# The last two batch tiles gathered by quarters, and the rests of the table splits kept in PSUM

## The diff under test

Two things change together. In the splits, the first subtraction writes its rest to PSUM (two halves, whose banks are later those of the dot products and the tower), and ScalarE's second cast and VectorE's second subtraction read it there; before, the rest was written back over the table in SBUF. And the last two tiles, not only the last, are laid out and gathered by quarters; the next-to-last tile has four hot fields in place of five, so one more gather, and its first six dot steps come one period earlier, between its own gathers.

```diff
 def hots(t, n_tiles):
-    return 0 if t == n_tiles - 1 else HOT
+    if t == n_tiles - 1:
+        return 0
+    return LAST_SINGLES if t >= n_tiles - BY_QUARTERS else HOT   
...
+    elif t == n_tiles - 2:
+        order = ("c0 d0 f l0 d1 1.0 d2 1.1 l1 c1 d3 1.2 d4 1.3 l2 d5 c2 d6 l3 d7 2.0 2.1 c3 d0+ c4 d1+ "
+                 "c5 d2+ d3+ c6 d4+ c7 d5+")
     elif t == n_tiles - 1:
-        order = ("c0 d0 f s d1 1.0 d2 1.1 c1 d3 1.2 d4 1.3 d5 d6 2.0 c2 d7 2.1 c3 f+ d0+ 1.0+ 1.1+ "
-                 "d1+ c4 1.2+ 1.3+ d2+ c5 d3+ d4+ c6 d5+ c7")
+        order = ("c0 d6 f s d7 1.0 1.1 c1 d0+ 1.2 1.3 d1+ 2.0 c2 2.1 c3 f+ d2+ 1.0+ 1.1+ d3+ "
+                 "c4 1.2+ 1.3+ c5 d4+ d5+ c6 c7")
...
+        with ExitStack() as early:
+            rest_ps = [early.enter_context(nc.psum_tensor(f"rest_ps{u}", [P, VH, D], F32)) for u in range(2)]
...
 # VectorE, split(j)
                     dve.wait_ge(parts_made_act, 4 * j + 1 + u)
-                    dve.tensor_tensor(x, x, part(0, j)[u], ALU.subtract).then_inc(parts_made_dve, 1)
-                for u, x in enumerate(halves_of):
+                    if j:
+                        dve.wait_ge(parts_made_dve, 4 * (j - 1) + 3 + u)
+                    dve.tensor_tensor(rest_ps[u][0:VP], x, part(0, j)[u], ALU.subtract).then_inc(parts_made_dve, 1)
+                for u in range(2):
                     dve.wait_ge(parts_made_act, 4 * j + 3 + u)
-                    dve.tensor_tensor(part(2, j)[u], x, part(1, j)[u], ALU.subtract).then_inc(parts_made_dve, 1)
+                    dve.tensor_tensor(part(2, j)[u], rest_ps[u][0:VP], part(1, j)[u], ALU.subtract).then_inc(parts_made_dve, 1)
...
 # ScalarE, split(j)
-                    act.copy(part(1, j)[u], x).then_inc(parts_made_act, 1)
+                    act.copy(part(1, j)[u], rest_ps[u][0:VP]).then_inc(parts_made_act, 1)
```

More of the change, by code:

```diff
@@ L26 @@
 QUARTERS = 4
+BY_QUARTERS = 2
 MAX_PIECE = 2048
@@ L61, in schedule @@
         order = "d0 c0 d1 l0 d2 c1 d3 l1 d4 c2 d5 c3 l2 d6 c4 l3 d7 c5 c6 l4 c7"
-    elif t < n_tiles - 1:
+    elif t < n_tiles - BY_QUARTERS:
         order = ("c0 d0 f l0 c1 d1 1.0 1.1 d2 c2 l1 d3 c3 1.2 1.3 d4 c4 l2 d5 c5 2.0 2.1 d6 "
@@ L76, in units @@
 def units(t, n_tiles, n_fields):
-    last = t == n_tiles - 1
+    last = t >= n_tiles - BY_QUARTERS
     begin = LAST_SINGLES if last else hots(t, n_tiles)
@@ L138, in lay_out_ids @@
     gathered = of_tile.copy()
-    gathered[-1, :, LAST_SINGLES:] = in_quarters(of_tile[-1, :, LAST_SINGLES:])
+    for t in range(-BY_QUARTERS, 0):
+        gathered[t, :, LAST_SINGLES:] = in_quarters(of_tile[t, :, LAST_SINGLES:])
     gathered = gathered.transpose(1, 0, 2).reshape(-1, P)
@@ L196, in uses_until @@
     def uses_until(t, quarter):
-        many = UNITS if t < TILES - 1 else UNITS // QUARTERS * (quarter + 1)
+        many = UNITS if t < TILES - BY_QUARTERS else UNITS // QUARTERS * (quarter + 1)
         return 1 + max(use_no[use] for use in uses if use[0] == t and (use[1] in "ls" or use[2] < many))
@@ L444, in dots @@
                 quarter = k * QUARTERS * DG // SQ
-                if k == 0 or n == TILES - 1 and k * DG % (SQ // QUARTERS) == 0:
+                if k == 0 or n >= TILES - BY_QUARTERS and k * DG % (SQ // QUARTERS) == 0:
                     for moved in ring_moved:
@@ L552, in move_turned @@
                 samples, slots, fields_in = slice(0, P), singles(t, TILES, N), 1
-            elif t < TILES - 1:
+            elif t < TILES - BY_QUARTERS:
                 samples, slots, fields_in = slice(0, P), units_of[t][k], 1
@@ L638, in _ @@
                         dve.wait_ge(ids_landed[1], 16)
-                        dve.tensor_tensor(ids_all[:, 1:TILES - 1, :], ids_all[:, 1:TILES - 1, :], starts_of(TILES - 2, 0), ALU.add).then_inc(rows_known, 1)
-                        dve.tensor_tensor(ids_all[:, TILES - 1:, :], ids_all[:, TILES - 1:, :], starts_of(1, 1), ALU.add).then_inc(rows_known, 1)
+                        dve.tensor_tensor(ids_all[:, 1:TILES - BY_QUARTERS, :], ids_all[:, 1:TILES - BY_QUARTERS, :], starts_of(TILES - 1 - BY_QUARTERS, 0), ALU.add).then_inc(rows_known, 1)
+                        dve.tensor_tensor(ids_all[:, TILES - BY_QUARTERS:, :], ids_all[:, TILES - BY_QUARTERS:, :], starts_of(BY_QUARTERS, 1), ALU.add).then_inc(rows_known, 1)
                     if kind == "l" and (t + 1, k) in one_hots:
```

## The program it belongs to

```python
# 32 tables of 1000, 1250 or 12500 rows x 256, 2048 samples, all float32
e = jnp.stack([tbl_f[ids[:, f]] for f in range(32)], axis=1)     # [2048, 32, 256]
z = jnp.einsum('bnd,bmd->bnm', e, e)[:, iu, ju]                  # pairs i < j
h = jnp.concatenate([z.reshape(2048, -1), dense_ctx], axis=1)    # [2048, 512]
h = jnp.maximum(h @ W_top1 + b_top1, 0.0)                        # 512 -> 512
h = jnp.maximum(h @ W_top2 + b_top2, 0.0)                        # 512 -> 256
y = h @ W_top3                                                   # 256 -> 1
```

## Where the time went without the edit

| | |
|---|---|
| median of 3 executions | 579.29 us (577.61 to 580.04) |
| profiled execution, its span | 578.68 us, 576.6 us |
| PE busy | 526.1 us (91%) |
| GpSimd busy | 417.1 us (72%), of which L394: 430 gathers, 416.4 us, mean 968 ns |
| L412 turning on PE: idle before it that a gather's DMA ended | 27.4 us over the span, 19.9 us of it in the first 62 us |
| L583 second subtraction, VectorE | 10 of 125x1024, mean 1241 ns |
| L580 first subtraction, VectorE | 10 of 125x1024, mean 1221 ns |
| L436 lookup matmuls, PE | 48 for one field of one tile, 2.68 us in the chain at 501.67 us |

### One profiled run, no edit

How to read it: one execution, slowest core, us unless ns; L and a number is a source line. 1 busy time by engine, 2 the same in 40 slices (tenths; PEclk the granted TensorE clock), 3 DMA queues, 4 the chain that set the end, 5 groups by cost and what they waited for, 6 DMA issues and landing times.

```text
span 576.6 us, 31631 instructions
## 1 busy us (share of the span) xinstructions
PE 526.1 (91%) x13371; PEld 488.4 (85%) x13371; DVE 291.0 (50%) x913; ACT 160.5 (28%) x324; POOL 417.1 (72%) x437
## 2 busy tenths in 40 slices
PE   0666999999999999999999999999999999999877
PEld 0556889999899999999999989899999989898766
DVE  2887464463646546464644546364464646223212
ACT  3553222222222222222222222222222222222221
POOL 6878777777777777777777777777777777777720
PEclk9986999999999999999999999999999999999998
DMA  8995343434334343434444443444444334333310
GB/s 199 274 281 161 106 134 109 134 111 131 112 111 134 105 138 106 138 106 113 131 114 130 111 132 107 114 130 114 129 116 129 112 108 112 108 111 105 109 44 2
DMA packets 31280, 71.64 MB, mean 124 GB/s; under 512 B 10888, under 2 KB 12191, under 8 KB 31139
## 3 DMA queue, kind: packets, MB, share of 16 engines
q0 software_dynamic: 20640, 56.39, 35.0%
q1 hardware_dynamic: 8627, 8.97, 6.0%
q10 hardware_dynamic: 1872, 4.26, 2.5%
HBM read 69.58 MB, written 0.01 MB: 121 GB/s over the span
## 4 chain that ended last, share of the span: by engine, by line
PE 57%; POOL 19%; DMA 9%; issue 8%; DVE 6%; ACT 0%; SPq 0%
PE ring_ps L436 20%; POOL rows L394 19%; PE dots_ps L456 12%; PE ring_ps L412 12%; DMA rows<-in_table,ids_all 8%; PE feat_ps L477 7%; PE hid_ps L489 3%; DVE parts L583 2%; DVE turned L580 2%; DVE one_hot L572 1%; PE feat_ps L468 1%; DVE turned L561 1%; DMA starts_sb<-in_starts 0%; DVE squares L594 0%; PE ring_ps L507 0%
## 5 line engine op out<-in xcount | busy, mean ns | idle before, releaser
L394 POOL DMA_INDIRECT rows<-in_table,ids_all x430 | 416.4, 968 | 133.7 <-issue 119.9
L436 PE MATMUL ring_ps<-one_hot,parts 125*128 125x128 bf16 x3600 | 218.7, 222 | 8.1 <-DVE turned L561 8.1
L436 PEld LDWEIGHTS ring_ps<-one_hot,parts 125*128 125x128 bf16 x3600 | 212.3, 99 | 10.0 <-issue 9.1
L561 DVE COPY turned<-ring_ps 128x128 f32<-128x128 f32 (+2 forms) x207 | 110.2, 533 | 190.4 <-PE ring_ps L412 122.2
L561 ACT COPY turned<-ring_ps 128x128 f32<-128x128 f32 (+2 forms) x207 | 106.6, 520 | 326.4 <-PE ring_ps L412 175.2
L572 DVE TENSOR_SCALAR one_hot<-hot_ids,row_no 125x128 bf16<-125x128 int32 (+1 forms) x568 | 129.2, 308 | 56.9 <-PE ring_ps L436 55.8
L412 PE MATMUL ring_ps<-ident,rows 128*128 128x128 f32 x860 | 122.6, 283 | 31.1 <-DMA rows<-in_table,ids_all 27.4
L412 PEld LDWEIGHTS ring_ps<-ident,rows 128*128 128x128 f32 x860 | 94.3, 143 | 37.6 <-issue 19.7
L456 PEld LDWEIGHTS dots_ps<-turned 128*32 128x32 f32 x8192 | 93.7, 110 | 31.1 <-issue 18.1
L456 PE MATMUL dots_ps<-turned 128*32 128x32 f32 x8192 | 112.2, 200 | 7.4 <-issue 4.7
L477 PE MATMUL feat_ps<-feats,w_sb 128*128 128x128 f32 x480 | 60.7, 279 | 0.0
(11 more groups left out here) (36 smaller groups left out, 62.6 us busy)
## 6 DMA issues: line engine op xcount, KB each, us to landing
single_rows<-in_table SPq DMA_DIRECT2D x896, 1.0 KB
rows<-in_table,ids_all POOLq DMA_INDIRECT x430
turned<-in_table SPq DMA_DIRECT2D x5, 896.0 KB
hot_ids<-in_ids ACTq DMA_DIRECT2D x13, 320.0 KB
w_sb<-in_W_top SPq DMA_DIRECT2D x1, 1024.0 KB, 21.9
hot_ids<-in_ids SPq DMA_DIRECT2D x2, 320.0 KB
turned<-in_table SPq DMA_DIRECT2D x5, 104.0 KB
w_sb<-in_W_top SPq DMA_DIRECT2D x1, 512.0 KB, 9.8
```

What stands on the lines that cost most here:

```text
L394: pool.indirect_dma_start(rows[n % ROWS][:, a, :], None, table, bass.IndirectOffsetOnAxis(ap=ids_all[:, t, f:f + 1], axis=0),).then_inc(ro ...
L436: last = pe.matmul(ring_ps[use % RING][:, c, 0, :], parts[:, x, h, v, c * P:(c + 1) * P], one_hot[:, v, h, :], start=(v == 0 and x == 0), ...
L561: copy(turned[t % 2][:, c, samples, slots[0]:slots[-1] + 1], ring_ps[use % RING][:, c, 0:len(slots) // fields_in, :].rearrange("p a (f s) ...
```

## Measured

The kernel now needs 1.1% less time.

The changed kernel takes 571.55 us (median of 4, 570.17 to 573.15) against 579.1 us before (median of 4): ratio 0.9886, 95% interval 0.9863 to 0.9908. The profiled execution has a span of 569.8 us, 6.8 us under the one before. That is inside the range of the prediction and 3.0 us under the time it named.

A forecast was written before the change was run, and what follows sets the result against it. The prediction took GpSimd's unbroken stream of gathers to set the end: 579.3 - 4.5 (stretching) + 1.25 (extra gather) - 1.5 (moved dot steps) = 574.5 us, between 571.5 and 578.

The forecast's parts named there:

- The main cause: Table splits: second subtractions with an input in PSUM stop stretching gathers, 1.0 us per split, 4.5 us net over five.
- The rival: Splits: stretching comes from first input or output and stays; extra gather costs 1.25 us, TensorE late; about 581.5 us; no own chance.
- gathers that fall otherwise on first subtractions: Splits: some 0.5 us taken off the gain of about 5 us, as the shifted gathers meet first subtractions differently.
- That TensorE can follow an earlier stream: After 62 us: TensorE still spent 7.5 us waiting for gathered rows, so it can follow a stream some microseconds earlier.
- The extra gather as +1.25 us on the path, and nothing for the lookup that it replaces: Next-to-last tile: one more gather adds 1.25 us to the stream; TensorE's lost lookup of 2.7 us is not counted.
- TensorE's backlog at the end: Last turning: 6.1 us after the last gather, 3.7 landing, TensorE 2.4 us behind; six moved dot steps give 1.5 us.
- Nothing gained behind the last turning: From the last turning to the kernel's end: nothing is shortened.

## Looking back

### Why the prediction was right, and where its sum was not

**The main cause is as forecast: second subtractions no longer hold up the gathers.** GpSimd issues one gather each 1.25 us from the start to 551.6 us and never stops, so time lost early is not made up by the stream later. Before, gathers that began in a second subtraction of a table split, with both inputs in SBUF, lost 4.09 us in all; with the first of its inputs in PSUM they lose 0.02 us. The first subtractions, still with two SBUF inputs but now with their output in PSUM, cost gathers 2.43 us against 2.50, so it is the inputs and not the place of the output. The forecast was 4.5 us; with only the rests moved to PSUM the kernel took 573.96 us against 578.52 us, 4.6 us less, of the 7.5 us between 579.1 and 571.55 us. The rival, that the stretching stays, is refuted.

That the two numbers are so close is partly luck. The forecast counted one second subtraction's stretch of 1.0 us in each of five splits; in the trace it was four gathers, 4.1 us. And it took off 0.5 us for gathers that fall otherwise on first subtractions; those lost 2.50 us before, 2.43 us in the changed kernel and 2.0 us with only the rests in PSUM, so nothing had to be taken off.

The Trainium skill, "SBUF — State Buffer", section "Who interferes with whom", says that a VectorE instruction with two SBUF inputs contends with a GpSimd instruction that reads SBUF, and one with at most one such input, outside the modes that use both ports, does not. The traces agree, with 4.09 and 0.02 us, though five of the nine gathers that began in second subtractions were not stretched; the gathers here read their row numbers from SBUF.

**That TensorE can follow an earlier stream: right, but only just.** At 250 us it was still level with the kernel before (250.04 against 250.30 us for tile 5), though the stream ran 5 us ahead; it caught up by tile 10 (413.88 against 419.24 us). It did so for the larger part by waiting less for rows between 62 and 505 us, 2.8 us in place of 6.3. By this, a batch of fewer tiles would have had less of the gain, which no run tried.

**The extra gather as +1.25 us on the path, and nothing for the lookup that it replaces: the step that failed.** The prediction took the end to wait for the last gather. The stream did become 1.25 us longer, but with one gather more and one lookup less, and nothing else changed, the last gather began 1.5 us later and the kernel was faster, 576.89 against 578.52 us. From the rows of the last tile's first unit on, TensorE waits for no rows in any of the traces, so its own work, its gaps and some short waits for VectorE and ScalarE set the end. That its work counts shows where 46 of the 48 matmuls of that lookup were left out and the gathers kept: 576.3 against 579.28 us.

By what way the lookup's 2.7 us are gained is only in part shown. In the traces of both of these runs TensorE waits for the last tile's first rows in place of the lookup, 2.19 and 2.08 us, where the kernel before waited 1.17 us for one late piece of them. What is less behind these rows in both is gaps of TensorE for which the profile names no cause, 3.1 and 3.0 us in place of 4.7. In the first of the two traces the way from these rows to the end is 2.1 us shorter than before (49.5 against 51.6 us); in the second, where the granted clock was 0.70 from 522.3 to 528 us, it is not (51.5 us).

**TensorE's backlog at the end: right in kind, too small.** The prediction took 3.7 us for rows to land and set that against the 6.1 us from the end of the last gather's 0.95 us, though the 3.73 us of the chain count from the start of a gather (496.80 us). So it found TensorE 2.4 us behind, of which the moved dot steps would give back 1.5. Two terms of this were off. In three runs where TensorE was early, the rows were turned 2.73, 2.74 and 2.83 us after their gather's start, so before, with 7.1 us from the last gather to the last turning, TensorE was some 4.3 us behind. And the last turning came 3.0 us closer to the last gather, 4.1 us in place of 7.1. Together the quarters and what goes with them (one gather more, one lookup less, dot steps moved forward) were put at +1.25 - 1.5 = -0.25 us; they measured -1.6 us alone (576.94 against 578.52 us) and 573.96 - 571.55 = 2.4 us on top of the rests in PSUM alone. By the medians this is most of the 3.0 us by which the forecast of 574.5 us was too high. It is not sharp: the ratios to the kernel before, 0.9886 with the whole change and 0.9911 with the rests in PSUM alone, are only some 1.4 us apart, and their intervals overlap.

How the 2.4 us divide stays open. With the dot steps left in the old order the changed kernel took 573.79 us, so on top of the rests in PSUM the dropped lookup and the quarters brought almost nothing and the moved steps about 2.2 us. With the rests in SBUF it was the other way round: 576.89 us with the lookup dropped and no step moved, 576.94 us with quarters and moved steps. In the trace of the old order TensorE waits 3.54 us for the last tile's first rows, so a lookup dropped before that wait would be turned into it, and moved steps would fill it; but the intervals overlap, and no run decides it.

**Nothing gained behind the last turning: held in the sum alone.** From the last turning to the end it is 18.7 us after and 18.8 us before. But the last dot products are done 553.91 - 551.08 = 2.8 us after the last turning, where it took 5.7 us before with a gap of 2.10 us in them; then a gap of 2.85 us, for which the profile names no cause, stands before the next-to-last tile's second layer, and takes it back.

### What to carry to other kernels

Where GpSimd feeds the kernel with indirect gathers, look at the length of each gather beside VectorE's timeline: two-input operations with both inputs in SBUF stretch them, and one input in PSUM frees them at no cost to VectorE. A stream without a stop is not yet what the end waits for: ask at the end how far the consumer stands behind the last landing, with the landing time taken from a run in which the consumer waited. Work taken from an engine can turn into a wait right behind it, as it did in three traces here (2.08, 2.19 and 3.54 us for rows): look for that wait before putting a price on the work, and for other work that could fill it.

### What the runs showed of the hardware

A gather that a subtraction stretched ended a fixed time after that one instruction. In the kernel before, the one begun at 25.32 us ended at 27.28 us, 0.82 us after the pair of second subtractions (24.06 + 2.40 = 26.46 us), and all nine gathers stretched beside subtractions there ended 0.82 us after the end of one. The five that began in second subtractions and kept their 0.95 us all began in the first 0.02 us of one; the four stretched began 0.07 us after its start. Of the ten in the changed kernel five began 0.14 to 0.15 us after its start and were not stretched, where in a first subtraction one that began 0.13 us after its start took 1.92 us (at 27.52 us). So it is not their timing that spares these five.

TensorE has gaps in its densest stretches, the dot steps with 64 small matmuls each, for which no wait is shown: 4.7 us in four gaps behind 505 us before, 2.5 us in four and one of 2.85 us after. The DMA records of the traces point to the loading of instructions. Packets of 16 KB on the queue called instruction come several us apart, and each of the 25 such gaps behind 505 us, over all seven traces, ends 1.3 to 1.6 us after one of these packets has landed. In the changed kernel the only DMA traffic between 553 and 557 us was such a packet; it landed at 555.20 us, and the gap of 2.85 us ended at 556.76 us. This is agreement in time; no run changed the loading. There were fewer of these gaps, two of 3.0 to 3.4 us in all, in the three traces that kept the old order of steps with a lookup less and had TensorE wait over 2 us for the last tile's first rows; in the kernel before and with only the rests in PSUM there were four, 4.7 to 4.8 us in all.

The gap at the end costs more than its length. The rows of stretches of the changed kernel (stretch, its length, busy time of PE, PEld, DVE, ACT and POOL, granted clock, DMA share, GB/s):

```profile
553.90:556.80 2.90, 0.05 (x2) 0.07 (x1) 1.65 (x4) 0.40 (x1) 0.00 (x0) 1.00 0.02 6
556.80:560.40 3.60, 3.57 (x13) 2.60 (x13) 0.00 (x0) 0.37 (x1) 0.00 (x0) 0.64 0.02 5
560.40:569.80 9.40, 6.21 (x41) 5.46 (x41) 2.43 (x8) 1.47 (x4) 0.00 (x0) 0.96 0.00 1
```

After the idle stretch the granted clock was 0.64 of full speed on average, so mostly at the lower of its two levels (1.2 and not 2.4 GHz), and the eight matmuls of the second layer took 2.75 us where the last tile's eight, at 564.44 us, took 1.89 us. Idle time did not always bring this. After TensorE had waited 2.19 us, with one gather more and one lookup less, the granted clock was 1.00 from 524.7 to 530 us; after it had waited 2.08 us, with the lookup's matmuls left out, it was 0.70 from 522.3 to 528 us.
